# A four-layer graph network on one core: dense rows beside gathers, slot rows beside scatters

### What does this kernel compute?

```python
# L0: ten hops of  out = 0.9 * segment_sum(w * out[col], row) + 0.1 * x,  over a constant
# L1: GCN:   prelu(segment_sum(norm * (x @ W)[row], col) + b), with a loop edge at each node
# L2: three Chebyshev filters of 2, 3 and 4 terms, softmax attention over the three, fusion
#     (h = fused @ fus_w + fus_b), batch norm over all nodes, relu
#     T0 = x, T1 = prop(x), T2 = 2 prop(T1) - T0, T3 = 2 prop(T2) - T1
#     prop(h) = segment_sum(wn * h[row], col)
# L3: two GINE convolutions:
#     h = x + segment_sum(relu(x[src] + e), dst);  h = relu(h @ W1 + b1);  h = relu(h @ W2 + b2)
```

### What was edited?

Layers 0 to 2 take the form that layer 3 had. `run_node_pass` and its subclasses go. A base class `Rows` (8 rows per partition, a four-deep ring) gets the layer norm as a sum, a centring, a square by ACT, a second sum and a scaling; `StartRows`, `GcnRows`, `ChebRows`, `NormRows` and `GineRows` stand on it. GCN and Chebyshev edge passes store their sums in slot order; dense rows of these layers are computed as jobs beside gathers, and the slots' rows in stages of their own that scatter 400-byte rows over the dense ones. The table of 292-wide `mixed` rows, its fill and `MixHops` are gone: one slot stage multiplies all four Chebyshev terms. The batch norm's sums come from a product of each row with itself and a one, added up by PE. The last layer's own-row stage is gone; slot rows of x3 come from the slots of x2 and mid in a second job beside the first GINE gather. The GCN edge pass takes its degrees one or two batches ahead. Cut to its core:

```diff
+    def centre(self, ph, dve, i):
+        if 0 <= i < self.count:
+            nc, rows, total = self.nc, self.rows[:, i % self.DEPTH, :, :], self.total[:, i % 2, :]
+            self.filled(ph, dve, i)
+            if i >= 2:
+                dve.wait_ge(self.sem(ph, "centred"), i - 1)
+            self.own.step(nc.vector.tensor_reduce(total, rows, AX_X, ALU.add))
+            self.own.wait()
+            nc.vector.scalar_tensor_tensor(rows, spread(total, C), -1.0 / C, rows, ALU.mult, ALU.add)\
+              .then_inc(self.sem(ph, "centred"), 1)
+    def vary(self, ph, dve, i):
+        if 0 <= i < self.count:
+            dve.wait_ge(self.sem(ph, "squared"), i + 1)
+            self.nc.vector.tensor_reduce(self.spread[:, i % 2, :], self.square[:, i % 2, :, :], AX_X, ALU.add)\
+                .then_inc(self.sem(ph, "varied"), 1)
+    def scale(self, ph, dve, i):
+        if 0 <= i < self.count:
+            nc, rows = self.nc, self.rows[:, i % self.DEPTH, :, :]
+            dve.wait_ge(self.sem(ph, "rooted"), i + 1)
+            if i >= 2:
+                dve.wait_ge(self.sem(ph, "ready"), i - 1)
+            nc.vector.reciprocal(self.inverse[:, i % 2, :], self.root[:, i % 2, :]).then_inc(self.sem(ph, "inverted"), 1)
+            if not self.scaled_by_act:
+                dve.wait_ge(self.sem(ph, "inverted"), i + 1)
+                dve.wait_ge(self.sem(ph, "squared"), i + 1)
+                nc.vector.tensor_tensor(rows, rows, spread(self.inverse[:, i % 2, :], C), ALU.mult)\
+                  .then_inc(self.sem(ph, "ready"), 1)
+    def scalar_norm(self, ph, act, q):
+        if not self.normed:
+            return
+        nc, i = self.nc, q // 2 - 1
+        if self.scaled_by_act and q % 2 == 1 and 0 <= i - 1 < self.count:
+            h = i - 1
+            act.wait_ge(self.sem(ph, "inverted"), h + 1)
+            act.wait_ge(self.sem(ph, "squared"), h + 1)
+            for g in range(self.GROUP):
+                row = self.rows[:, h % self.DEPTH, g, :]
+                ins = nc.scalar.activation(row, row, ACT.Copy, scale=self.inverse[:, h % 2, g:g + 1])
+            ins.then_inc(self.sem(ph, "ready"), 1)
+        if 0 <= i < self.count:
+            if q % 2 == 0:
+                act.wait_ge(self.sem(ph, "centred"), i + 1)
+                if i >= 2:
+                    act.wait_ge(self.sem(ph, "varied"), i - 1)
+                nc.scalar.activation(self.square[:, i % 2, :, :], self.rows[:, i % self.DEPTH, :, :], ACT.Square)\
+                  .then_inc(self.sem(ph, "squared"), 1)
+            else:
+                act.wait_ge(self.sem(ph, "varied"), i + 1)
+                if i >= 2:
+                    act.wait_ge(self.sem(ph, "ready"), i - 1)
+                nc.scalar.activation(self.root[:, i % 2, :], self.spread[:, i % 2, :], ACT.Sqrt,
+                                     bias=self.eps[:, 0:1], scale=1.0 / C).then_inc(self.sem(ph, "rooted"), 1)
...
+class GcnRows(Linear):
...
+        if 0 <= q < 2 * self.count:
+            if q % 2 == 0 and i >= self.DEPTH:
+                self.left(ph, dve, i - self.DEPTH)
+            g0 = q % 2 * 4
+            low, what = self.low[:, q % 2, :, :], self.product[q % self.banks][:, :, :]
+            dve.wait_ge(self.sem(ph, "product"), q + 1)
+            if q >= 2:
+                dve.wait_ge(self.sem(ph, "taken"), q - 1)
+            self.own.step(nc.vector.tensor_scalar(low, what, 0.0, self.a[:, 0:1], ALU.min, ALU.mult))
+            self.own.wait()
+            nc.vector.scalar_tensor_tensor(self.rows[:, m, g0:g0 + 4, :], what, 0.0, low, ALU.max, ALU.add)\
+              .then_inc(self.sem(ph, "taken"), 1)
+            if q % 2:
+                dve.wait_ge(self.sem(ph, "taken"), q + 1)
+                self.landed(ph, dve, i)
+                self.own.step(nc.vector.tensor_copy(self.wide_rows[:, m, :, C:WIDE], self.tiles["x"][:, m, :, C:WIDE]))
+                self.own.step(nc.vector.tensor_tensor(self.rows[:, m, :, :], self.rows[:, m, :, :], self.x_rows[:, m, :, :],
+                                                      ALU.add))
+                self.own.wait()
+                dve.sem_inc(self.sem(ph, "filled"), 1)
...
+class ChebRows(Rows):
...
+    def copy(self, ph, eng, q, act):
+        if not 0 <= q < 2 * self.count:
+            return
+        n = len(self.sources)
+        for j in range(n):
+            if (self.copies[j] == "act") == act:
+                u = q * n + j
+                eng.wait_ge(self.sem(ph, "turned"), u + 1)
+                if q >= 2:
+                    eng.wait_ge(self.sem(ph, "product"), (q - 1) * (1 if self.narrow else 4))
+                into, what = self.turned_rows[0:C, q % 2, j, :, :], self.turned[u % self.turns][:, :, :]
+                if act:
+                    self.nc.scalar.activation(into, what, ACT.Copy).then_inc(self.sem(ph, f"copied{j}"), 1)
+                else:
+                    self.nc.vector.tensor_copy(into, what).then_inc(self.sem(ph, f"copied{j}"), 1)
...
+            def weighted(n):
+                return self.mixed[:, m, :, n * C:(n + 1) * C], spread(score[:, :, n], C)
+            own.step(nc.vector.tensor_tensor(rows, *weighted(0), ALU.mult))
+            own.step(nc.vector.tensor_tensor(self.part[:, 0, :, :], *weighted(1), ALU.mult))
+            own.step(nc.vector.tensor_tensor(self.part[:, 1, :, :], *weighted(2), ALU.mult))
+            own.wait()
+            own.step(nc.vector.tensor_tensor(rows, rows, self.part[:, 0, :, :], ALU.add))
+            own.wait()
+            own.step(nc.vector.tensor_tensor(rows, rows, self.part[:, 1, :, :], ALU.add))
+            own.wait()
+            dve.sem_inc(self.sem(ph, "ready"), 1)
...
+            for c in range(4):
+                act.wait_ge(self.sem(ph, "product"), 4 * q + c + 1)
+                nc.scalar.activation(self.mixed[:, m, q % 2 * 4 + c, :], self.product[c][:, 0:MIX], ACT.Copy)\
+                  .then_inc(self.sem(ph, "taken"), 1)
+        i = q // 2 - 1
+        if not self.part_out and q % 2 == 0 and 0 <= i < self.count:
+            act.wait_ge(self.sem(ph, "scored"), i + 1)
+            nc.scalar.activation(self.score[:, i % 2, :, :], self.score[:, i % 2, :, :], ACT.Exp)\
+              .then_inc(self.sem(ph, "exponent"), 1)
...
+    def turn(self, ph, pe, q, j):
+        n = len(self.sources)
+        if j < n and 0 <= q < 2 * self.count:
+            name, i, u = self.sources[j][0], q // 2, q * n + j
+            if q % 2 == 0 and j == 0:
+                self.landed(ph, pe, i)
+            if u >= self.turns:
+                before = u - self.turns
+                pe.wait_ge(self.sem(ph, f"copied{before % n}"), before // n + 1)
+            for g in range(4):
+                ins = self.nc.tensor.transpose(self.turned[u % self.turns][:, g, :],
+                                               self.tiles[name][:, i % self.DEPTH, q % 2 * 4 + g, 0:C], self.k.ident[:, :])
+            ins.then_inc(self.sem(ph, "turned"), 1)
+    def tensor(self, ph, pe, q):
+        nc, n = self.nc, len(self.sources)
+        valid = 0 <= q < 2 * self.count
+        if valid:
+            for j in range(n):
+                pe.wait_ge(self.sem(ph, f"copied{j}"), q + 1)
+        for c in range(4):
+            self.turn(ph, pe, q + 1, c)
+            if not valid:
+                continue
+            if self.narrow:
+                if c == 0 and q >= 2:
+                    pe.wait_ge(self.sem(ph, "taken"), q - 1)
+                into = self.product[q % 2][:, c, 0:MIX - self.low]
+            else:
+                if q:
+                    pe.wait_ge(self.sem(ph, "taken"), 4 * (q - 1) + c + 1)
+                into = self.product[c][:, 0:MIX]
+            for j, (_, _, power) in enumerate(self.sources):
+                rows = C + 1 if power == 0 else C
+                start = self.from_column(power)
+                ins = nc.tensor.matmul(into[:, start - self.low:], self.turned_rows[0:rows, q % 2, j, c, :],
+                                       self.k.folded[0:rows, power, start:MIX], start=(j == 0), stop=(j == n - 1),
+                                       skip_group_check=True)
+            if not self.narrow or c == 3:
+                ins.then_inc(self.sem(ph, "product"), 1)
+        i = q // 2 - 2
+        if not self.part_out and q % 2 == 1 and 0 <= i < self.count:
+            pe.wait_ge(self.sem(ph, "ready"), i + 1)
+            for g in range(self.GROUP):
+                ins = nc.tensor.matmul(self.sum[:, 0:C + 1], self.rows[:, i % self.DEPTH, g, :],
+                                       self.wide_rows[:, i % self.DEPTH, g, 0:C + 1],
+                                       start=(i == 0 and g == 0), stop=(i == self.count - 1 and g == self.GROUP - 1),
+                                       skip_group_check=True)
+            ins.then_inc(self.sem(ph, "summed"), 1)
...
+class NormRows(Rows):
...
+    def pool_run(self, ph, pool):
+        if self.by_pool:
+            for i in range(self.count):
```

(121 more changed lines are left out.)

1309 lines of the change are left out of this document (484 added, 825 removed).

### What does the profiler show before the change?

One profiled execution on the slowest core, in us unless ns is written; L12 is line 12 of the kernel. 1 busy time (PEld: TensorE's weight loads), 2 busy tenths in 40 slices (PEclk: granted clock), 3 DMA queues, 4 the chain that ended last, 5 costly groups with the idle time before them and its releaser, 6 DMA issues. The chain is left out here.

```text
span 19498.6 us, 112697 instructions
## 1 busy us (share of the span) xinstructions
PE 4989.7 (26%) x21148; PEld 3673.9 (19%) x21148; DVE 7925.3 (41%) x22330; ACT 4445.0 (23%) x12525; POOL 9261.5 (47%) x9572
## 2 busy tenths in 40 slices
PE   0013100000000000000006500466655406665566
PEld 0002100000000000000005400244444304443344
DVE  7540224333343333227118722100356682362465
ACT  0000222111111111016124422333211151241231
POOL 0734456565656556761760166555100005456657
PEclk9955555555555555555555555677777756656555
DMA  5403423322333333116115422222233364453453
GB/s 169 156 32 151 147 71 102 98 89 89 95 99 92 93 91 90 49 60 233 32 29 181 158 66 65 69 66 66 97 118 118 122 212 136 156 180 121 141 168 105
DMA packets 882044, 2149.88 MB, mean 110 GB/s; under 512 B 323642, under 2 KB 335621, under 8 KB 860033
## 3 DMA queue, kind: packets, MB, share of 16 engines
q1 hardware_dynamic: 539648, 1558.93, 23.5%
q0 software_dynamic: 325760, 507.15, 9.5%
q10 hardware_dynamic: 16128, 78.68, 1.0%
HBM read 1267.25 MB, written 916.16 MB: 112 GB/s over the span
## 5 line engine op out<-in xcount | busy, mean ns | idle before, releaser
L547 POOL DMA_INDIRECT hop_odd_raw<-hop_table,i_hop x1176 | 1112.4, 946 | 589.2 <-issue 394.8
L547 POOL DMA_INDIRECT hop_even_raw<-hop_table,i_hop x1176 | 1112.3, 946 | 580.1 <-issue 362.0
L547 POOL DMA_INDIRECT cheb_raw<-cheb_table,i_cheb x784 | 748.4, 955 | 309.0 <-issue 236.3
L600 DVE SCALAR_TENSOR_TENSOR cheb_total<-cheb_ends,dst_joins,cheb_rows 128x96 f32<-128x96 f32 x168 | 54.7, 326 | 1937.2 <-ACT cheb_rows L646 1362.8
L1322 PE MATMUL cheb_mixing<-folded,cheb_hops_turned 96*128 96x292 f32 x2352 | 825.4, 503 | 0.0
L1969 POOL DMA_DIRECT2D mid<-cheb_nodes_rows x56 | 30.0, 535 | 1637.2 <-DVEq L2368 1637.2
L1011 POOL DMA_INDIRECT own_raw<-x,i_dst x392 | 370.9, 946 | 902.8 <-POOLq L88 563.2
L2190 PE MATMUL cheb_nodes_product<-folded,cheb_nodes_turned_rows 97*128 97x292 f32 x1568 | 550.7, 502 | 695.5 <-DVE cheb_nodes_mixed L2336 592.8
L600 DVE SCALAR_TENSOR_TENSOR hop_odd_total<-hop_odd_total,src_joins,hop_odd_rows 128x96 f32<-128x96 f32 x1008 | 328.5, 326 | 944.7 <-remote 582.1
L600 DVE SCALAR_TENSOR_TENSOR hop_even_total<-hop_even_total,src_joins,hop_even_rows 128x96 f32<-128x96 f32 x1008 | 328.4, 326 | 938.6 <-remote 529.7
L1214 POOL DMA_INDIRECT mixed<-cheb_mixed,dst_end x392 | 384.2, 980 | 638.3 <-ACT cheb_mixed L1348 535.9
(11 more groups left out here) (481 smaller groups left out, 21538.2 us busy)
## 6 DMA issues: line engine op xcount, KB each, us to landing
mixed<-map_dst_fill SPq DMA_DIRECT2D x56, 2044.0 KB
cheb_nodes_mixed<-mixed SPq DMA_DIRECT2D x56, 2044.0 KB
hop_odd_res<-hop_table SPq DMA_DIRECT2D x168, 336.0 KB
hop_table<-hop_odd_sums SPq DMA_DIRECT2D x168, 336.0 KB
hop_even_res<-hop_table SPq DMA_DIRECT2D x168, 336.0 KB
hop_table<-hop_even_sums SPq DMA_DIRECT2D x168, 336.0 KB
start_x<-x_and_map SPq DMA_DIRECT2D x56, 700.0 KB
x<-start_normed ACTq DMA_DIRECT2D x56, 700.0 KB
```

The costliest lines, as they stand in the source:

```text
L547: pool.indirect_dma_start(out=raw_rows[:, b % RAW, g, :], out_offset=None, in_=table, in_offset=bass.IndirectOffsetOnAxis(ap=index[:, t:t ...
L600: nc.vector.scalar_tensor_tensor(into, before, side.joins[:, t:t + 1], rows[:, w, g, :], ALU.mult, ALU.add).then_inc(s["chained"], 1)
```

### What were the times without the change?

| what | us |
|---|---|
| median of 3 runs (19,551.92 to 19,645.81) | 19,613.53 |
| profiled execution / its span | 19,500.54 / 19,498.6 |
| map stage: first fill issue to the next stage's first instruction | 1,252.2 to 2,083.9 |
| hop stages and start pass: stretch of the start pass | 8,740 to 9,164 (424.00) |
| GCN edge pass with scatter: stretch | 9,164 to 10,290 (1,126.00) |
| GCN node pass: stretch | 10,290 to 11,112 (822.00) |
| Chebyshev: first, second gather pass: stretches | 593.00 each |
| batch norm and its node pass: stretch | 15,526 to 16,080 (554.00) |
| second GINE pass / its slot stage: stretches | 690.00 / 618.00 |

### Faster or slower?

Run time went down by 7.3%.

The changed kernel took 18,190.0 us (median of 4 runs, 18,152.84 to 18,207.96) against 19,613.1 us before (4 runs, 19,551.92 to 19,645.81): a ratio of 0.9275, 95% interval 0.9248 to 0.9302, or 1,423 us less. The profiled execution has a span of 18,190.6 us, 1,308 us less than that of before; that of before was itself some 115 us under its median, so 115 us of the 1,423 cannot be placed in a trace.

A forecast was written before the change was run, and what follows sets the result against it. Each stage between barriers was taken to run at its slowest in-order engine's pace; Chebyshev, GINE, map and GCN savings, less 50 us at the start, summed to 1,460 us less: 18,150 us, range 17,650 to 18,700.

The forecast's parts named there:

- strongest way to slower: Chebyshev: dense rows not overlapping gathers (1,668 us on top), slot stage 2,040 us; kernel near 20,400 us; slower given 0.03.
- the dense rows would cost 254 us in the first two gather passes: Chebyshev cheb1 and cheb2: the node pass's 784 dense row groups ride there, 254 us more.
- the third (cheb3) would give 934: Chebyshev third gather: becomes a plain pass instead of 1,527 us, 934 us less.
- the forecast's 720: Chebyshev cheb1 and cheb2 carrying dense rows: 720 us each, as PE and ScalarE hand on to each other.
- the slot stage at 1,200 us: New Chebyshev slot stage: 392 groups at about 3.1 us with the gram, 1,200 us.
- the forecast's 2.9: Chebyshev slot stage: 2.9 us per group for four transposes and 880 columns, before the gram.
- GCN by 80 us less: GCN layer: 530 us own stage, 720 us pass and 620 us slot stage replace 1,948 us, 80 us less.
- the batch-norm stage at +50 us: Batch norm after Chebyshev: VectorE waits for each square, some 50 us more.
- GINE by 100 less: GINE layer: own-row stage (783 us) disappears, gine1 rises to 1,080 us, its slots to 930; net 100 us less.
- start by 50 more: Start of the kernel: 50 us more.
- map by 230 less: Map stage: loses its 2,044 KB fills and falls to POOL's pace, 230 us less.
- The rule that the forecast began with: Whole kernel: between barriers, each stage runs at the pace of its slowest in-order engine, so terms are summed by stage.

### Why the forecast total was met, though several of its terms were not

The forecast was 18,150 us, 1,460 less than before; 18,190 us were measured.

**The main cause.** The Chebyshev layer gives 1,259 of the 1,308 us by which the profiled spans differ. It is the dense rows that pay: as a node pass they took 1,663 us, and now they add 251 us to two gather passes (the batch norm and the slot products take 153 us of this back). Measured apart, their new form is worth 937 us and their place beside the gathers some 480. The old form made PE and VectorE take turns: the node pass took 29.7 us per batch of 14 row groups (56 batches). Part of one batch of the kernel before (start, duration, engine, line, operation; in brackets the idle time before and what ended it):

```profile
14511.78 1.56 DVE L2362 TENSOR_TENSOR cheb_nodes_rows<-cheb_nodes_rows,cheb_nodes_part 128x1344 f32<-128x1344 f32 x1
14513.50 1.56 DVE L2365 TENSOR_TENSOR cheb_nodes_square<-cheb_nodes_rows 128x1344 f32<-128x1344 f32 x1 [0.16 <-DVE cheb_nodes_rows L2362]
...
14516.46 4.26 PE L2190 MATMUL cheb_nodes_product<-folded,cheb_nodes_turned_rows 97*128 97x292 f32 x8 [10.94 <-DVE cheb_nodes_mixed L2336]
...
14526.96 2.13 PE L2190 MATMUL cheb_nodes_product<-folded,cheb_nodes_turned_rows 97*128 97x292 f32 x8
...
14527.66 1.99 DVE L2336 SCALAR_TENSOR_TENSOR cheb_nodes_mixed<-cheb_nodes_mixed,cheb_nodes_factor,cheb_nodes_product 128x292 f32<-128x292 f32 x4 [6.38 <-PE cheb_nodes_product L2190]
```

VectorE, which took every product off PSUM itself, mixes and squares in six operations of 1.56 us (the last two are shown); PE stands idle for 10.94 us. Its next eight records then take 4.26 us, the same eight later in the batch 2.13. The stretches of these two (the last three columns: granted clock, DMA share, GB/s) show the clock at its lower level, 1.2 GHz, after the idle time and at 2.4 GHz later:

```profile
14516.40:14520.60 4.20, 4.14 (x8) 2.52 (x8) 2.85 (x7) 0.00 (x0) 0.00 (x1) 0.50 0.99 311
...
14526.90:14529.10 2.20, 2.19 (x10) 1.39 (x8) 1.44 (x3) 0.00 (x0) 0.00 (x0) 1.00 0.37 71
```

In between, PE makes its column sums and VectorE waits 6.38 us. Over the pass, the waits for the mixing alone are:

```profile
PE cheb_nodes_product L2190 <- DVE cheb_nodes_mixed L2336: 592.8, 55, 10.9
```

In the new form ScalarE takes the products off. The same work in a stage of its own (the changed kernel with the dense rows taken out of the gather passes):

```profile
12606.61 0.95 DVE L1313 TENSOR_TENSOR cheb_dense_base_weighted<-cheb_dense_base_mixed,cheb_dense_base_score 128x768 f32<-128x768 f32 x1
...
12606.76 2.13 PE L1394 MATMUL cheb_dense_base_product<-folded,b_dense_base_turned_rows 97*128 97x292 f32 x8
...
12609.64 1.33 ACT L1348 ACTIVATE cheb_dense_base_mixed<-cheb_dense_base_product 128x292 f32<-128x292 f32 x4 [2.08 <-DVEq L1319]
```

PE multiplies while VectorE mixes. That stage takes 726 us, PE busy for 639 of them at a granted clock of 0.98 (before: 0.78). VectorE is busy 568 us in it, and was busy 996 us in the old pass: 385 us of mixing straight from PSUM are ScalarE's copies now (267 us), and 87 us of squares are gone. Given back to VectorE, the taking-off alone makes the stage 1,017 us; leaving out 13 of 14 column-sum products of the old pass made that 221 us shorter. These two runs, one execution each, show two parts of the 937 us between 1,663 and 726, some 290 and 220; the rest (smaller batches, no squares on VectorE, the clock) was not separated. Then the overlap: kept beside the gathers, the dense rows cost 251 us instead of 726; taken out of the passes they made the kernel 494 us slower (18,683.9 us). The forecast's strongest way to slower, dense rows that do not overlap and cost 1,668 us, with a slot stage of 2,040, fails throughout: they do overlap, by themselves they take 726, and the slot stage takes 948.

**Right: the dense rows would cost 254 us in the first two gather passes (cheb1, cheb2), and the third (cheb3) would give 934.** Measured +251 and −927. PE and ScalarE do hand on to each other there: in the 719 us of the first pass PE waits 152 us for ScalarE, and the gathers wait 74 us for it. But no sum stood behind the forecast's 720, so its size was a guess that came true.

**Mis-sized, on the good side: the slot stage at 1,200 us.** It took 948. The forecast used 503 ns for a product of 292 columns and 350 ns for a transpose, mean durations of one record. That was wrong twice, in opposite directions: each product is two records (2,352 for 1,176 products), and records overlap, so the busy time is the price. In the third pass of before 2,352 records were busy for 825.4 us, 351 ns each, and a transpose 202.6/784 = 258 ns, at a clock of 0.76. In the new slot stage (busy, mean ns of one, idle before):

```profile
L1394 PE MATMUL cheb_slots_ends_product<-folded,b_slots_ends_turned_rows 97*128 97x292 f32 (+3 forms) x3136 | 658.3, 352 | 0.0
...
L1369 PE MATMUL cheb_slots_ends_turned<-ident,cheb_slots_ends_term 128*96 128x128 f32 x1568 | 239.8, 275 | 62.7 <-DVE b_slots_ends_turned_rows L1244 41.3 <-DMA cheb_slots_ends_term<-hop_table 21.1
```

That is 210 ns for a record of 220 columns on average (880 over four products) and 153 ns for a transpose. At the old prices a group would be 8 x 351 x 220/292 + 4 x 258 = 3.15 us without its column sums, near the forecast's 2.9 for the same, so the two errors all but cancel. At the new ones it is 2.29, and the stage ends at 948/392 = 2.42. PE, idle for only 87 of the 948 us, has a granted clock of 0.98. What the forecast missed is the clock that PE gets when its gaps are filled. Against the 927 us that the third pass gave, the slot stage is about even (+21): moving the slot products was no gain in itself.

**Wrong sign: GCN by 80 us less.** It took 157 us more. The forecast summed an own-row stage of 530 us, a pass of 720 and slots of 620; they took 670, 793 and 646. With the GCN dense rows on their own, the first two took 539 and 618 us, so these passengers (work carried beside the gathers) cost 131 and 175 us. The forecast's own-row stage had room for the gathers alone and took 140 us more; its pass had 102 us for the passengers and took 73 more; the slots took 26 more. In the own-row stage of 670 us no engine is busy for over 382 us. The trace shows what the gathers wait for: a step of VectorE or ScalarE that frees their buffer and stands in that engine's list among the passenger's steps (total us, times, longest):

```profile
POOL own_raw L1555 <- DVE own_degree L1562: 114.2, 15, 14.5
```

```profile
POOL gcn_raw L542 <- ACT gcn_rows L663: 181.2, 41, 16.0
```

Without passengers the first wait is gone, and of the second 16.1 us are left.

Why VectorE and ScalarE come late to these steps in the own-row stage is open; the releasers that the trace gives for their own waits are long-finished transfers. Overlap still pays there (with the dense rows on their own the kernel is 422 us slower). But the layer now makes 1,176 indirect transfers on POOL where it made 784. The stage that gathers the own rows is new, and even alone takes 539 us, more than the 445 that the overlap gives back.

**Under-sized: the batch-norm stage at +50 us.** It took +132. VectorE does wait for the squares, as forecast, for 78 us in all. What the forecast left out is its own list, 92 us longer (576 us busy of 686): an addition there takes twice its time (last section), and the layer norm's sum, centring and second sum take it 281 us, where statistics instructions took 189 before.

**Near: GINE by 100 less, start by 50 more, map by 230 less.** Measured −68, +48 and −204. Inside GINE two misses cancel: the first pass took 1,254 us, not 1,080, and its slots 725, not 930. In that pass VectorE is busy 737 us, near the forecast's 760, but PE waits 481 us for VectorE's copies. The map stage did not fall to POOL's pace: POOL's last transfer there begins at 1,699 us, and the stage ends at 1,880. Of the 204, 129 are the dropped fill, shown by putting it back (map stage 835 us again); 74 are in the second sort, where putting the fill back changed nothing. That was not explained.

Thus the total was met by luck: its errors cancel. A slot stage forecast 252 us too dear covered most of what GCN (237 us) and the batch norm (82) took more than forecast. By the stages of the traces the change gave 1,308 us, 152 short of the forecast 1,460; that the medians differ by 1,423 comes from the profiled execution of before, 115 us under its median. The rule that the forecast began with, that a stage runs at the pace of its slowest engine, fits the slot stage (PE busy 861 of 948 us) but not the stages that carry passengers: there the busiest engine has 447 of 719, 382 of 670 and 739 of 1,254 us, and the waits between the lists make the rest.

### What carries over to other kernels?

Before asking what a stage gains by lying beside another, look whether two engines take turns inside it: here giving the products' way out of PSUM to an engine that does not mix was some 290 of 937 us, and the overlap on top gave 480. Price matmuls by busy time per record at the clock of a full PE, not by the mean duration in a stage with gaps. And count the indirect transfers: a layer that gained 392 of them, a stage of 539 us by itself, lost by the change although its overlap worked.

### What was not expected of the hardware?

In the new batch-norm stage the first of two element-wise operations was given to POOL, and VectorE gained nothing. The two groups (busy, mean ns), and one pair of them in the timeline of the kernel after:

```profile
L1494 DVE TENSOR_TENSOR cheb_norm_x_mid<-cheb_norm_x_mid,coefficients 128x768 f32<-128x768 f32 x98 | 189.8, 1937 | 7.9 <-POOL cheb_norm_x_mid L1480 7.9
L1480 POOL TENSOR_TENSOR cheb_norm_x_mid<-cheb_norm_x_mid,coefficients 128x768 f32<-128x768 f32 x98 | 183.7, 1875 | 486.7 <-DMA cheb_norm_x_mid<-mid 486.7
```

```profile
14180.29 1.81 POOL L1480 TENSOR_TENSOR cheb_norm_x_mid<-cheb_norm_x_mid,coefficients 128x768 f32<-128x768 f32 x1 [2.51 <-DMA cheb_norm_x_mid<-mid]
14180.44 2.47 DVE L1494 TENSOR_TENSOR cheb_norm_x_mid<-cheb_norm_x_mid,coefficients 128x768 f32<-128x768 f32 x1
```

VectorE's addition begins 0.15 us after POOL's multiplication and ends 0.81 us after its end; an operation of the same shape takes VectorE 0.95 to 0.96 us in the dense rows. In the mean it takes 1,937 ns, 98 x 0.98 = 96 us more in the stage, about what its own multiplication would cost. The same line of code runs once more in this kernel, in the first GINE pass, where VectorE makes both operations and POOL only gathers (duration in ns: least, median, most):

```profile
L1494 DVE TENSOR_TENSOR cheb_norm_x_mid<-cheb_norm_x_mid,coefficients x98: 946/2010/2586, 14167.4 to 14824.7; 128x768 f32<-128x768 f32 x98
L1494 DVE TENSOR_TENSOR gine_x_mid<-gine_x_mid,coefficients x49: 957/957/959, 14946.9 to 16039.8; 128x768 f32<-128x768 f32 x49
```

So it is POOL's element-wise operation, not the addition or its shape, that goes with the longer time. The Trainium skill, "SBUF — State Buffer", section "SBUF: two separate sides", says that VectorE and GpSimd share a pair of ports under an exclusive lock, which whichever starts first holds for its whole instruction, and that a VectorE operation with two SBUF inputs has to wait in this way for a GpSimd operation that reads SBUF. This pair agrees, with 2.47 against 0.96 us. What the stage would take if VectorE multiplied again was not run.
